# A convolution layer takes half of its encoded tokens from a DRAM tensor and computes the other half a second time

**Trace summary.** The page is one execution under the profiler, slowest core; times in us unless marked ns, Lnnn a source line. Parts: engine busy times, 40 slices in busy tenths (PEclk is TensorE's granted clock), DMA queues, the critical chain, the costliest instruction groups (busy, mean ns, idle before and its releaser), DMA issues. The chain is left out here.

```text
span 4358.6 us, 105196 instructions
## 1 busy us (share of the span) xinstructions
PE 3609.4 (83%) x42910; PEld 1884.9 (43%) x42910; DVE 2430.3 (56%) x3168; ACT 1852.6 (43%) x3380; POOL 656.4 (15%) x845
## 2 busy tenths in 40 slices
PE   1399999999999999999996559999899987555554
PEld 0244444444444444444442237777655553233332
DVE  5456666566665666655652675566688875222121
ACT  1234445444444444444442325554455544233332
POOL 0101101111111111111100213122344430000000
PEclk9599999999999999999998769999999999555555
DMA  8323323333233322232310510000000000000000
GB/s 141 91 65 76 81 70 89 79 77 81 70 77 88 76 76 73 71 93 71 73 51 10 121 34 3 3 3 3 11 19 14 19 15 0 0 19 0 19 19 19
DMA packets 95256, 218.43 MB, mean 50 GB/s; under 512 B 38843, under 2 KB 47171, under 8 KB 94883
## 3 DMA queue, kind: packets, MB, share of 16 engines
q1 hardware_dynamic: 65379, 124.35, 12.2%
q0 software_dynamic: 29504, 88.48, 8.2%
HBM read 49.06 MB, written 25.37 MB: 17 GB/s over the span
## 5 line engine op out<-in xcount | busy, mean ns | idle before, releaser
L452 PE MATMUL ps<-conv_hi,cw_glu_hi 128*128 128x512 f16 x2048 | 779.8, 381 | 4.6 <-DVE conv_lo L683 4.6
L453 PE MATMUL ps<-conv_lo,cw_glu_hi 128*128 128x512 f16 x2048 | 777.5, 380 | 0.0
L454 PE MATMUL ps<-conv_hi,cw_glu_lo 128*128 128x512 f16 x2048 | 777.5, 380 | 0.0
L1872 PE MATMUL ps<-rn_yx,fw_vw 128*32 128x32 f32 x4096 | 331.3, 252 | 298.7 <-ACT rn_yx L1884 296.5
L693 DVE SCALAR_TENSOR_TENSOR conv_th<-ps,cw_bglu,conv_th 128x512 f32<-128x512 f32 x256 | 192.1, 751 | 431.3 <-PE ps L454 430.0
L381 POOL DMA_DIRECT2D conv_zb<-conv_zt x384 | 193.4, 510 | 1498.3 <-PE ps L437 880.7
L1872 PEld LDWEIGHTS ps<-rn_yx,fw_vw 128*32 128x32 f32 x4096 | 193.5, 141 | 436.5 <-ACT rn_yx L1884 434.1
L1884 ACT ACTIVATE rn_yx<-ps 64x32 f32<-64x32 f32 x1024 | 194.6, 190 | 433.8 <-PE ps L1872 433.8
L452 PEld LDWEIGHTS ps<-conv_hi,cw_glu_hi 128*128 128x128 f16 x2048 | 200.2, 98 | 344.1 <-DVE conv_sv L697 62.9
L437 PE MATMUL ps<-conv_zb,cw_toep 64*32 64x64 f32 x8192 | 288.1, 219 | 72.3 <-DMA conv_za<-conv_zt 62.8
L437 PEld LDWEIGHTS ps<-conv_zb,cw_toep 64*32 64x32 f32 x8192 | 247.3, 107 | 183.5 <-issue 183.5
(11 more groups left out here) (345 smaller groups left out, 6379.6 us busy)
## 6 DMA issues: line engine op xcount, KB each, us to landing
conv_za<-conv_zt SPq DMA_DIRECT2D x128, 264.0 KB, 4.4
conv_zb<-conv_zt POOLq DMA_DIRECT2D x128, 264.0 KB, 4.7
conv_za<-conv_zt SPq DMA_DIRECT2D x256, 131.9 KB, 5.4
conv_zb<-conv_zt POOLq DMA_DIRECT2D x256, 131.9 KB, 5.5
prep_xall<-in_x_dram SPq DMA_DIRECT2D x8, 1024.0 KB, 29.3
conv_xin<-in_x_dram SPq DMA_DIRECT2D x32, 256.0 KB, 3.4
conv_xo<-in_x_dram POOLq DMA_DIRECT2D x64, 128.0 KB, 2.7
conv_tokens<-conv_xo POOLq DMA_DIRECT2D x64, 128.0 KB, 2.4
```

The lines of the kernel that those rows point to most:

```text
L452: pe.matmul(o, w.glu_hi[:, k, col], t.hi[:, par, k, tok], start=(k == 0), stop=False)
L453: pe.matmul(o, w.glu_hi[:, k, col], t.lo[:, par, k, tok], start=False, stop=False)
L454: mm = pe.matmul(o, w.glu_lo[:, k, col], t.hi[:, par, k, tok], start=False, stop=(k == CH - 1))
L1872: mm = pe.matmul(ps[k:k + Q, n % 8, 0:B], f.vw[:, k:k + Q], t.yx[:, n, :], start=True, stop=True)
```

**Starting point.**

| | before |
|---|---|
| time, median of 3 runs (lowest to highest) | 4357.6 us (4356.29 to 4357.65) |
| the profiled execution: its time, its span | 4360.12 us, 4358.6 us |
| TensorE busy (matmul) | 3609.4 us, 83% |
| VectorE busy | 2430.3 us, 56% |
| ScalarE busy | 1852.6 us, 43% |
| GpSimd busy | 656.4 us, 15% |
| bytes moved by DMA | 218.43 MB |
| from 1000 to 1800 us: TensorE, VectorE, ScalarE busy | 789.05, 491.68, 379.52 us |
| the same stretch: granted TensorE clock, DMA share | 1.00, 0.31 |

**Reference program.**

```python
h = jnp.einsum('bdl,de->ble', u, W_enc) + b_enc          # 64 -> 512 channels
...
z = jnp.swapaxes(h, 1, 2)
n_fft = L + L_MAX
y = jnp.fft.irfft(jnp.fft.rfft(z, n=n_fft) * jnp.fft.rfft(K, n=n_fft), n=n_fft)[..., :L]
y = y + D[:, None] * z
y = jax.nn.gelu(jnp.swapaxes(y, 1, 2))
g = y @ W_glu + b_glu
g = g[..., :D_MODEL] * jax.nn.sigmoid(g[..., D_MODEL:])
h = _layernorm(h + g, ln_gamma, ln_beta)
out = h @ W_dec + b_dec
```

**Modification.** SyncE stores chunks 1 and 3 of `zs` to a new DRAM tensor, behind the window copies of the same chunk. ScalarE issues a fetch of 512 tokens into `zr` at each even n, for n + 1, and waits for the store before it writes `zs` with the next even chunk. `again` runs at even n only, and at odd n VectorE adds `zr` (scaled) where it added the PSUM bank. The preparation shares some semaphores that were separate.

```diff
@@ def conv(nc, i, w, bank, t_d, z_d):
+                def keep(G0, par, c, b):
+                    hold(sp, s.sp_passed, s.e_sb, NP * G0 + NT * c + 2 * b + 2)
+                    if c == 1 and b == 0 and (not isinstance(G0, int) or G0 >= 2):
+                        hold(sp, s.sp_passed, s.s_ready, NP * (G0 - 1))
+                    at = slice(L * b, L * b + L)
+                    sp.dma_start(z_d[par, c // 2, :, at], t.zs[:, at]).then_inc(stash[b], 16)
+
-                def body(g, more):
+                def body(g, par, more):
                     if more:
                         load(g + 2, 0)
                     for c in range(CH):
                         for b in range(GB):
                             windows(sp, s.sp_passed, t.za, C, wa, g + 1, c, b)
+                        for b in range(GB):
+                            if c % 2 == 1:
+                                keep(g + 1, 1 - par, c, b)
                     if more:
                         load(g + 2, 1)
...
                         if this:
-                            again(g, par, n)
+                            if n % 2 == 0:
+                                again(g, par, n)
                             if n >= 1:
                                 decode(g, n - 1)
...
                     if n % 2 == 0:
                         after(act, s.tr, 8 * G0 + 2 * (c - 1) + n // 2 + 1)
+                        if c % 2 == 0:
+                            after(act, stash[n // 2], 16 * (2 * G0 + c // 2))
                     act.activation(t.zs[:, BK * n:BK * n + BK], EP, ACT.Identity, scale=1.0 / SC, bias=w.benc[:, c:c + 1]).then_inc(s.e_sb, 1)
...
+                def fetch(g, par, n):
+                    j, m = n // CH, n % CH
+                    act.wait_ge(stash[j // 2], 16 * (2 * g + m // 2 + 1))
+                    act.dma_start(t.zr[:, :], z_d[par, m // 2, :, BK * j:BK * j + BK]).then_inc(s.zr_in, 16)
...
+                        if this and n % 2 == 0:
+                            fetch(g, par, n + 1)
                         if this:
                             gate(g, n)
...
-                        after(dve, s.r_ps, NP * (G0 - 2) + 8)
+                        after(dve, s.r_ps, NP // 2 * (G0 - 2) + 4)
                     else:
-                        after(dve, s.r_ps, NP * (G0 - 1))
+                        after(dve, s.r_ps, NP // 2 * (G0 - 1))
...
-                    dve.wait_ge(s.r_ps, NP * g + n + 1)
                     after(dve, s.dec_ps, NP * g + n - 1)
+                    if n % 2 == 1:
+                        dve.wait_ge(s.zr_in, 16 * (NP // 2 * g + n // 2 + 1))
+                        dve.scalar_tensor_tensor(out=t.sv[:, n % 2, :], in0=t.zr[:, :], scalar=SC, in1=th,
+                                                 op0=ALU.mult, op1=ALU.add).then_inc(s.s_ready, 1)
+                        return
+                    dve.wait_ge(s.r_ps, NP // 2 * g + n // 2 + 1)
                     dve.scalar_tensor_tensor(out=t.sv[:, n % 2, :], in0=RP, scalar=w.bencs[:, m:m + 1], in1=th,
                                              op0=ALU.add, op1=ALU.add).then_inc(s.s_ready, 1)
...
+    z_d = nc.dram_tensor("encoded", (2, CH // 2, P, GT), F32, kind="Internal").ap()
```

More of the change, by code:

```diff
@@ L124, in prepare @@
             csum=([P, C], F32), flip=([P, P], F32), rows=([P, 2, Q, 2 * Q], F32)))
-        s = sems(nc, ctx, "prep", "x_in s4_in wts_in masks exps gn_mean gn_var gn_sqrt dve kp_ready kp_out toep_in0 toep_in1 toep_in2 toep_in3 flip_ps flip_sb cs fold")
-        toep_in = [s.toep_in0, s.toep_in1, s.toep_in2, s.toep_in3]
+        s = sems(nc, ctx, "prep", "x_in s4_in wts_in masks exps gn_mean gn_sqrt dve kp_ready kp_out toep_in0 toep_in1 flip_ps flip_sb cs")
+        toep_in = [s.toep_in0, s.toep_in1]
         with nc.allow_non_contiguous_dma(reason="per-channel vectors, 2 KB each"), nc.Block() as block:
@@ L149, in _ @@
                         src = bass.AP(kp_d.tensor, (P * c + Q * q) * KPW + 1, [[1, Q], [KPW, Q], [1, 2 * Q]])
-                        sp.dma_start(t.rows[Q * q:Q * q + Q, c % 2, :, :], src).then_inc(toep_in[c], 16)
+                        sp.dma_start(t.rows[Q * q:Q * q + Q, c % 2, :, :], src).then_inc(toep_in[c % 2], 16)
             @block.gpsimd
@@ L191, in _ @@
                 act.wait_ge(s.masks, 7)
-                act.wait_ge(s.gn_var, 1)
+                act.wait_ge(s.cs, 1)
                 act.activation(t.dev[:, :], bank[1][:, 0:HB], ACT.Sqrt, bias=w.lneps[:, :]).then_inc(s.gn_sqrt, 1)
@@ L199, in _ @@
                 for c in range(CH):
-                    pe.wait_ge(toep_in[c], 16 * 4)
+                    pe.wait_ge(toep_in[c % 2], 16 * 4 * (c // 2 + 1))
                     for k in range(4):
@@ L215, in _ @@
                 pe.wait_ge(s.gn_mean, 3)
-                pe.matmul(bank[1][:, 0:HB], t.pairavg[:, :], t.gms[:, 1, :], start=True, stop=True).then_inc(s.gn_var, 1)
-                pe.wait_ge(s.fold, 1)
+                pe.matmul(bank[1][:, 0:HB], t.pairavg[:, :], t.gms[:, 1, :], start=True, stop=True).then_inc(s.cs, 1)
+                pe.wait_ge(s.kp_ready, 2)
                 for c in range(CH):
@@ L342, in _ @@
                 link(dve.tensor_copy(t.wdec2[:, :, 0:C], t.wdec[:, :, :]))
-                dve.tensor_copy(t.wdec2[:, :, C:P], t.wdec[:, :, :]).then_inc(s.fold, 1)
-                dve.wait_ge(s.cs, 2)
+                dve.tensor_copy(t.wdec2[:, :, C:P], t.wdec[:, :, :]).then_inc(s.kp_ready, 1)
+                dve.wait_ge(s.cs, 3)
                 link(dve.tensor_scalar(t.csum[:, :], bank[2][:, 0:C], 1.0 / DM, None, ALU.mult))
@@ L348, in _, with conv @@
                 link(dve.tensor_tensor(w.bdec[0:C, :], bank[3][0:C, 0:1], t.bdec0[0:C, :], ALU.add))
-def conv(nc, i, w, bank, t_d):
+def conv(nc, i, w, bank, t_d, z_d):
     G, TP, EP, RP, D = bank[0:4], bank[4], bank[5], bank[6], bank[7]
@@ L361, in conv @@
             hi=([P, 2, CH, GT], F16), lo=([P, 2, CH, GT], F16), th=([P, 2, BK], F32), sv=([P, 2, BK], F32),
-            sq=([P, 2, BK], F32), dv=([P, L], F32), rm=([P, L], F32)))
+            sq=([P, 2, BK], F32), zr=([P, BK], F32), dv=([P, L], F32), rm=([P, L], F32)))
         dec, v, rs, msq = t.dv[0:C, :], t.dv[C + Q:P, :], t.rm[0:C, :], t.rm[C + Q:P, 0:BK]
         s = sems(nc, ctx, "conv", "x_in xo_in0 xo_in1 nrm u_ready e_ps e_sb blank tr wa00 wa01 wa02 wa03 wa10 wa11 wa12 wa13 wb00 wb01 wb02 wb03 wb10 wb11 wb12 wb13 tp_ps gelu_done y_ready hi_ready "
-                          "lo_ready gate_ps glu_ps r_ps th_ready gs s_ready sq_ready dec_ps msq_ready v_ready ln rs_ready mul t_ready t_out passed sp_passed pool_passed")
-        xo_in = [s.xo_in0, s.xo_in1]
+                          "lo_ready gate_ps glu_ps r_ps stash0 stash1 zr_in th_ready gs s_ready sq_ready dec_ps msq_ready v_ready ln rs_ready mul t_ready t_out passed sp_passed pool_passed")
+        xo_in, stash = [s.xo_in0, s.xo_in1], [s.stash0, s.stash1]
         wa = [[s.wa00, s.wa01, s.wa02, s.wa03], [s.wa10, s.wa11, s.wa12, s.wa13]]
@@ L403, in _ @@
                 load(0, 1)
-                body(-1, True)
-                body(0, True)
+                body(-1, 1, True)
+                body(0, 0, True)
                 with sp.Fori(1, GN // 2 - 1) as it:
                     for e in range(2):
-                        body(it * 2 + (e - 1), True)
-                body(GN - 3, True)
-                body(GN - 2, False)
+                        body(it * 2 + (e - 1), 1 - e, True)
+                body(GN - 3, 1, True)
+                body(GN - 2, 0, False)
             @block.tensor
@@ L1953, in conv_attention_rnn @@
             prepare(nc, i, w, bank, kp_d)
-            conv(nc, i, w, bank, t_d)
+            conv(nc, i, w, bank, t_d, z_d)
         a = attn_weights(nc, ctx)
```

**Predicted.** TensorE was taken as the limit in the convolution's steady part. From 4357.6 us, minus 55 for removed encodings, plus 23 for the stores' waits and 5 for fetches, gave about 4330 us, range 4301 to 4362.

**Effect.** The edit cost 0.56% of the run time.

| | before | after |
|---|---|---|
| time, median (lowest to highest), 4 runs each | 4356.94 us (4355.58 to 4357.65) | 4383.27 us (4378.35 to 4387.36) |
| ratio after to before, 95% interval | | 1.0056 [1.0043, 1.0070] |
| the profiled execution: its time, its span | 4360.12, 4358.6 us | 4387.36, 4385.6 us |
| TensorE busy (matmul) | 3609.4 us, 83% | 3556.4 us, 81% |
| bytes moved by DMA | 218.43 MB | 285.46 MB |

The kernel is 26 us slower. TensorE's busy time fell by 53 us, about as much as the removed encodings (an estimated 55 us): the work is gone, and TensorE waits for longer than it is spared.

The account below looks back on a forecast made before the run.

Parts of the forecast that it names:

- the removal: Second encoding for odd n: 128 pairs of matmuls at 0.216 us each no longer run on TensorE, 55 us saved.
- The limit: Convolution's steady part: TensorE is the limit, its longest waits 9.7 and 1.3 us in 800, so removed work shortens the kernel.
- The slack: Window copies of one chunk: they end 1.5 to 2.5 us before TensorE needs them.
- The stores: Stores behind window copies in SyncE's queue: ScalarE's staging write waits, 1 to 2 us lost per group, 16 to 32 in all.
- The fetches: Fetches into `zr`, 1 us of transfer each: they push some window copies past their slack, 5 us lost.
- The way to the other side: Late stores and delayed window copies lose 96 us against 55 won, 4399 us; chance of slower by over 0.2%: 0.14.
- The second half: Window copies in each of 16 groups: the fetches delay two of them by 1 us each.
- the first: Stores in each of 16 groups: the store lands 4 us late.

**Why the prediction was wrong.**

The forecast was 4330 us; the kernel took 4383. The main cause of the slowdown: two of the eight fetches per group, at steps n = 2 and n = 8, ran at the same time as window copies (the DMA copies from `zt` to `za` and `zb`) for which TensorE's Toeplitz matmuls wait. With these two issued one step earlier, into a second buffer of the fetched tile, the kernel took 4351.8 us, a ratio to before of 0.9985 instead of 1.0056. It could turn the sum only because the removal was worth half of what was counted. Against the forecast, the removal brought 27.5 us less, the fetches cost 34 us more and the stores 8 us less, which makes up the 53 us.

**The limit.** The prediction said that TensorE is the limit, and that what it no longer has to do shortens the kernel: this step failed. TensorE was busy for 789 of 800 us, but between the Toeplitz matmuls of two chunks DMA copies ran beside its work and took as long: intervals of 11.75 to 11.93 us in the median, of which it worked 11.2 to 11.6. One of the two second encodings in each of the three intervals before chunks 1, 2 and 3 was removed, three of the eight per group, and these intervals stayed as long: 36.09 us in sum before, 36.07 with the removal alone. Before chunk 0, where the copies start after its transposition, three more were removed, an estimated 1.3 us, and 0.64 us of that was gained. With the encodings removed and neither stores nor fetches added, the kernel took 4330.9 us against 4358.4, 27.5 us gained and not 55; the waits for the copies rose from 1.80 to 3.75 us per group. The size of the removed work itself was right: busy time fell by 53 us.

**The slack.** The prediction took 1.5 to 2.5 us of slack for the copies from the DMA rate in one group of 16: the bytes stopped near 1227 us, and TensorE was taken to need them near 1229. In that very case the last copy landed at 1227.87 and the first Toeplitz matmul started at 1228.38. Over 13 groups this distance was 0.29 to 0.74 us in every chunk, and TensorE's waits showed 8.1 us for these copies in 800 us: there was hardly any slack. A row of waits on the engine that counts tells of slack more surely than the end of a burst in a strip of 3.5 us slices.

**The stores.** Foreseen were 16 to 32 us, by ScalarE's wait for the store before it writes the next chunk to the staging buffer. Added alone they cost 15 us. The wait was there, 47.2 us at ScalarE in 14 groups of the changed kernel, 3.4 us each, but TensorE waited for ScalarE's write only 5.5 us in 1820 us. The rest came in part as later copies: with the stores alone the waits for the copies were 4.29 us per group against 3.75, 8.6 us in 16 groups.

**The fetches.** For the fetches the prediction counted 5 us, and this was the worst-sized term: added alone they cost 38.6 us. The prediction itself had each fetch as 1 us of transfer, pushing copies past their slack; with hardly any slack, the waits grew by 1.1 us before chunk 0 (0.63 to 1.75) and 0.85 before chunk 2 (1.05 to 1.90), in 16 groups 31 us. The Trainium skill, page "DMA: Bandwidth & Descriptors", section "Issuing engines are not separate DMA queues", states that transfers started by ScalarE, SyncE or GpSimd run on the same DMA engines and interleave. The traces agree: beside a fetch on ScalarE's queue the copies of chunk 2 on the two other queues took 12.15 us in the median from the first issue to the last landing, and 11.02 without any fetch.

**The way to the other side.** The prediction priced a slower kernel at 4399 us: 4 us lost in each group to a late store, and two copies per group delayed by 1 us each. The second half is what happened. Of the first, ScalarE did wait 3.4 us per group for the store, but the stores cost the kernel only 15 us, about 1 us per group. The second half should have been the forecast for the fetches, since the step numbers at which they are issued and those at which the copies run stood in the program.

**A term not counted.** After some of the longer waits TensorE was granted the lower clock for some 3 us: six times between 380 and 2200 us in the changed kernel, five times with the fetches alone, four with the stores alone, three with the fetches alone and two of them moved, and never in the kernel before or with the removal alone. In those stretches the Toeplitz steps of a chunk took up to 1.7 us longer (16.03 against 14.35 us), so some 9 us in all are lost this way in the changed kernel; with the fetches alone, five such stretches could be the 7 us between the 31 us of waits and the 38.6 measured. These shares are estimates from the traces and were not measured by a run of their own.

Sum by runs: -27.5 for the removal, +15.0 for the stores, +38.6 for the fetches, +26 us; measured +26.3.

**What to carry to other kernels.**

Where a transfer starts at one stage of an engine and its landing starts the next, compare the whole interval with the engine's work in it: here they were even, and work removed there was worth nothing, however busy the engine looked. Place new transfers outside the times at which copies without slack run: added alone, the same eight fetches per group cost 38.6 us, and about 7 us with two of them issued one step earlier (each taken against the kernel before on its own chip). Price a removal and an addition in separate runs, as their sum hides both.

**What the runs showed of the hardware that was not expected.**

A wait of about 2 us in a stream of matmuls can be followed by a stretch at the lower clock: in the changed kernel, from 380 to 2200 us, the first slow matmul was seen 1.0 to 1.9 us behind the end of waits of 1.95 to 2.65 us, six times, with the granted clock at 0.57 over the 4 us from 1267 us and single matmuls at 0.61 to 0.63 us instead of 0.38. Other waits as long had no such stretch behind them (2.47 us, ending at 1077.16 us), and with the stores alone one such stretch began at 2164.60 us behind two shorter waits of 1.33 and 0.60 us. The Trainium skill, page "TensorE: Matmul & The Clock Gate", section "HAM oscillation — how this bites in real kernels", tells of waits for DMA behind which the next matmuls start at the low clock; this trace agrees for six of its 54 waits for the copies and not for the others.

VectorE's addition of 128x512 elements took 692 ns with both operands in SBUF and 751 with one in PSUM.
